# Gated cross-attention and routed FFN on one core: scores and PV of two head pairs per visit to the array

## The chip, the core and the metric

The kernel runs on one core of a Trainium2 chip. The core has a matrix engine (TensorE, PE in the rows), VectorE (DVE), ScalarE (ACT), GpSimd (POOL) and a queue that issues DMAs (SyncE, SP). Each engine takes its instructions strictly in the order in which the program lists them. Matrix products land in PSUM, which has eight banks of 128 x 512 fp32. The metric is the device time of one execution in microseconds; less is better.

## What is computed

Sixteen images, each with 256 tokens of 256 features, and a context of the same size.

```python
def _L0_xattn_ref(keys, queries, values, Wq, Wk, Wv, Wo):      # keys = values = ctx, queries = layernorm(x)
    q = jnp.einsum('bsd,hde->bhse', queries, Wq)                # 16 heads of 64
    k = jnp.einsum('bsd,hde->bhse', keys, Wk)
    v = jnp.einsum('bsd,hde->bhse', values, Wv)
    scores = jnp.einsum('bhqe,bhke->bhqk', q, k) / 8            # causal mask, softmax
    out = jnp.einsum('bhqk,bhke->bhqe', attn, v)
    return concat @ Wo
def _L0_ffn_ref(x, w_router, W_qkv, W_out, g1, g2, W1, W2, W3):
    scores = x @ w_router
    _, idx = jax.lax.top_k(scores, 128)                         # 128 of 256 tokens
    h = rmsnorm(x_sel, g1)
    # small causal attention: 16 heads of 16 over the 128 chosen tokens
    h2 = rmsnorm(x_sel + x_attn, g2)
    x_ff = jax.nn.silu(h2 @ W1.T) * (h2 @ W2.T) @ W3.T          # inner width 682
    return x.at[idx].set(x_sel + x_attn + x_ff)
x = x + tanh(g_xattn) * xattn(ctx, layernorm(x), ctx)
x = x + tanh(g_ffn) * ffn(layernorm(x))
```

## The kernel before

The main loop runs over images; one turn is one image. The order of the instructions on every engine is written out by hand. In turn `i` the cross attention of image `i` is mixed with two parts of the FFN: the routing and small attention of image `i-1` (`F1` to `F7`) and the rest of image `i-2` (`F8` to `F15`). Turn 0 also turns the weights of the FFN round (22 `weight_unit`s: transposes on PE, a rounded copy by ACT, the remainder by DVE). After turn 14 comes a tail with the attention of image 15 and the FFN of images 14 and 15. There, `warm` puts spare transposes between steps.

The 16 heads are handled as 8 pairs. For pair `p`:

- `proj` makes q and k in bank `bkQK` (12 products of 256 columns), DVE copies them to `qkF` (`qk_copy`).
- `scores` multiplies q by k for both heads. A head has 64 rows, so head 0 uses rows 0 to 63 of the array and head 1 rows 64 to 127, at the same time, each into a bank of its own (`bkS`). For each head the second 128 queries meet 256 keys and the first 128 queries 128.
- `mask_min` (DVE) masks and takes the row minimum, `exp` (ACT) exponentiates, `recip` (DVE), `normalise` (POOL, one instruction for each of four blocks). All this stands in `pm`, which has one place for an even and one for an odd pair.
- `p_T0` and `p_T1` transpose the probabilities into `bkO` (4 and 2 transposes); `p0_copy` (ACT) and `p1_copy` (DVE) take them out.
- `pv` multiplies by v. The result has 64 rows, so the two heads use the left and the right 64 columns of the array at the same time. `o_hi_` (ACT) and `o_lo_` (DVE) take it out of `bkO` as a rounded part and a remainder. `wo` multiplies four pairs by Wo (24 products of 256 columns).

`product` makes three products for each chunk (high by high, high by low, low by high), each at 128 x 128 of the array. A product with fp32 operands (`scores`, `pv`, the small scores `F6`, the small PV `F8`) is recorded as two matmuls. `F6` makes the scores of 16 small heads of 16 rows; head group `r` stands at rows `32r`. `F6(b, 0)` does groups 0 and 1 into `bkB` and `bkA`, and later in the turn `F6(b, 1)` does 2 and 3 into the same banks. `F8` uses four groups of 32 columns of the array. `F12` makes the gate and the up projection in three pieces of 228, 228 and 226 columns, each piece both products in bank `bkC`.

What runs side by side in the array is the important point here: in a visit to `scores` the array is cut in two by rows, in a visit to `pv` in two by columns, in `F6` by rows of 32, in `F8` by columns of 32, and everything else uses it whole.

Of the kernel before, what the change touches and what calls it, by code (L numbers as in the profile page):

```python
# [30 lines left out]
P = 128  # L31
# [10 lines left out]
FCH = [(0, 228), (228, 228), (456, DFF - 456)]  # L42
# [18 lines left out]
def build(nc, x, ctx_in, g_xattn, g_ffn, Wq, Wk, Wv, Wo, w_router, W_qkv, W_out, g1, g2, W1, W2, W3, out):  # L61
    with ExitStack() as es:
# [31 lines left out]
        with nc.sbuf_tensor("raw", [P, 8 * 1024], F32) as raw_head:  # L94
# [19 lines left out]
        qkF = sb("qkF", [P, 2, S])  # L114
        pm = sb("pm", [P, 2, 768])
        p0F = sb("p0F", [P, 2, S])
        p1F = sb("p1F", [P, 2, P])
# [16 lines left out]
        h = sb("h", [P, D])  # L134
# [16 lines left out]
        r1X = sb("r1X", [P, 1536], F32R)  # L151
# [14 lines left out]
        gX = r1X[:, :].rearrange("p (s c n) -> p s c n", s=2, c=NF)  # L166
# [13 lines left out]
         fx_lo, fsca, fky, ft1, fot, out_d, w3z, gz) = [s[n] for n in names]  # L180
# [66 lines left out]
        def score_banks(b, g):  # L247
            if b == B - 1 and g == 1:
                return bkS[:, 0, :], bkS[:, 1, :]
            return bkB[:, :], bkA[:, :]  # L250

        def f_scores(b, r):
            if b == B - 1 and r >= 2:
                return pm[:, r % 2, 0:512].rearrange("p (t k) -> p t k", t=4)
            return sf[:, r % 2, :, :]

        def gate_bank(b, j):
            if b == B - 1 and j > 0:
                return bkS[:, j - 1, :]
            return bkC[:, :]  # L260
# [8 lines left out]
        def _(eng):  # L269
# [42 lines left out]
            load_rows(w1_raw, W1, w_in5)  # L312
            eng.wait_ge(up, last_unit[4] + 1)
# [4 lines left out]
            def iteration(i):  # L318
                if i + 1 < B:
# [11 lines left out]
        def _(eng):  # L331
# [50 lines left out]
            def zero_g_rest(b):  # L382
                if b == 0:
                    eng.wait_ge(ul, NU)
                    eng.memset(gb[:, DFF:NF * P], 0.0).then_inc(gz, 1)

            def f_norm(b, r):
# [3 lines left out]
                eng.tensor_tensor(f_scores(b, r), f_scores(b, r), w, ALU.mult).then_inc(fnm, 1)  # L391
# [1473 lines left out]
```

## Time and profile before

| what | value |
|---|---|
| time, median of 3 runs | 1028.29 us (1027.77 to 1028.36) |
| the profiled execution, its own time | 1027.84 us |
| its span in the trace | 1026.1 us |
| around the span | 1.7 us |
| PE busy | 1009.1 us, 98% of the span |
| DVE, ACT, POOL busy | 67%, 63%, 41% |
| granted TensorE clock | 1.00 of full speed |

An engine is busy while an instruction of it is open in the trace. The instructions of PE overlap in its pipeline, so a duration of one matmul says little; what counts is the distance from the start of one to the start of the next.

### The profile page before, as it was taken

The page shows a single profiled execution, that of the slowest core. Times are in us where ns is not written, and L with a number is a line of the kernel's source. Part 1 is how long each engine was busy: PE and PEld are TensorE (multiplying, and loading weights), DVE is VectorE, ACT ScalarE, POOL GpSimd, SP SyncE. Part 2 cuts the span into 40 slices and gives each one's busy share as a digit, 9 for nine tenths or more (in the row PEclk, how much of TensorE's full clock was granted, in tenths as well). Part 3 has the DMA queues.
Part 4 walks back from the last instruction along what each step waited for, and adds up shares of the span by engine and source line. Part 5 has one row for each costly group of instructions (what it writes and reads, how often), then busy time and mean ns, then how long its engine had stood idle before and what let it go on. Part 6 is the DMA issues. An engine that isn't in the chain of part 4 may idle for free.

```text
span 1026.1 us, 24467 instructions
## 1 busy us (share of the span) xinstructions
PE 1009.1 (98%) x8784; PEld 883.8 (86%) x8784; DVE 688.6 (67%) x2983; ACT 646.1 (63%) x2258; POOL 416.9 (41%) x767
## 2 busy tenths in 40 slices
PE   7899999999999999999999999999999999999998
PEld 5788898888888888888888889888888888888897
DVE  5876686666768666676766667676666866667563
ACT  5765757566575756757566666757567575665642
POOL 3145453433535344253444435343343534424321
PEclk9999999999999999999999999999999999999999
DMA  9310100101010010100001010010101001000000
GB/s 242 102 32 1 32 2 2 43 1 43 1 43 2 2 43 1 42 2 23 21 2 42 2 42 2 2 42 2 42 2 43 2 1 43 1 22 1 2 12 22
DMA packets 34888, 25.82 MB, mean 25 GB/s; under 512 B 14588, under 2 KB 34512, under 8 KB 34768
## 3 DMA queue, kind: packets, MB, share of 16 engines
q1 hardware_dynamic: 34768, 24.26, 8.0%
q8 instruction: 71, 1.16, 0.5%
q14 instruction: 49, 0.40, 0.1%
HBM read 20.06 MB, written 4.19 MB: 24 GB/s over the span
## 4 chain that ended last, share of the span: by engine, by line
PE 95%; DVE 2%; ACT 1%; issue 0%; POOL 0%; DMA 0%; ACTq 0%; DVEq 0%; POOLq 0%
PE bkQK L481 17%; PE bkW L481 17%; PE bkS L555 10%; PE bkC L481 9%; PE bkO L588 7%; PE bkA L481 4%; PE bkO L566 3%; PE bkB L681 3%; PE bkO L575 3%; PE bkO L567 3%; PE bkO L590 3%; PE bkQK L492 2%; PE bkB L701 2%; PE bkB L692 1%; PE bkA L692 1%; PE bkC L741 1%
## 5 line engine op out<-in xcount | busy, mean ns | idle before, releaser
L397 POOL TENSOR_SCALAR pm<-pm,ri 128x256 f32<-128x256 f32 (+1 forms) x512 | 212.4, 435 | 413.5 <-DVE ri L1408 413.5
L1061 ACT ACTIVATE pm<-pm,mn 128x256 f32<-128x256 f32 (+1 forms) x512 | 225.7, 446 | 20.3 <-DVE mn L1403 20.2
L1403 DVE CUSTOM_DVE_ANT_0 pm<-bkS,mask 128x256 f32<-128x256 f32 (+1 forms) x512 | 151.5, 352 | 1.1 <-PE bkS L555 1.1
L1037 ACT ACTIVATE p0F<-bkO 128x512 f32<-128x512 f32 x128 | 75.8, 592 | 98.3 <-PE bkO L567 97.6
L481 PE MATMUL bkQK<-zX,wqX 128*128 128x256 f32 x768 | 122.6, 295 | 1.3 <-DVE zX L1370 1.3
L555 PE MATMUL bkS<-qkF 64*128 64x256 f32 (+1 forms) x1024 | 118.2, 349 | 0.9 <-DVE qkF L1392 0.8
L481 PE MATMUL bkQK<-cX,wkX 128*128 128x256 f32 x768 | 112.9, 283 | 0.6 <-DVE wkX L1370 0.5
L555 PEld LDWEIGHTS bkS<-qkF 64*128 64x128 f32 x1024 | 88.2, 186 | 28.0 <-issue 16.6
L1370 DVE TENSOR_TENSOR oX<-bkO,oX 128x256 fp32r<-128x256 f32 x128 | 54.0, 422 | 85.2 <-ACT oX L1037 83.7
L1112 ACT ACTIVATE stage<-stage,mf 128x128 f32<-128x128 f32 x248 | 96.0, 391 | 17.7 <-DVE mf L1499 17.7
L1412 DVE COPY p1F<-bkO 128x256 f32<-128x256 f32 x128 | 53.2, 416 | 79.1 <-PE bkO L575 79.0
L1037 ACT ACTIVATE oX<-bkO 128x256 fp32r<-128x256 f32 x128 | 48.9, 382 | 89.8 <-PE bkO L590 89.6
L481 PE MATMUL bkW<-wvX,cX 128*128 128x512 f32 x384 | 103.3, 404 | 0.9 <-DVE wvX L1370 0.9
L481 PEld LDWEIGHTS bkQK<-cX,wkX 128*128 128x128 f32 x768 | 100.9, 191 | 1.1 <-issue 0.5
L391 POOL TENSOR_TENSOR stage<-stage,rif 128x512 f32<-128x512 f32 x62 | 64.6, 1042 | 91.1 <-DVE rif L1505 91.1
L481 PEld LDWEIGHTS bkQK<-zX,wqX 128*128 128x128 f32 x768 | 99.1, 189 | 2.3 <-DVE zX L1370 1.6
L481 PE MATMUL bkW<-woX,oX 128*128 128x256 f32 x768 | 99.5, 286 | 0.0
L1061 ACT ACTIVATION_READ_ACCUMULATOR pm<-pm,mn 128x1 f32 x512 | 97.9, 191 | 0.0
L481 PEld LDWEIGHTS bkW<-woX,oX 128*128 128x128 f32 x768 | 93.7, 191 | 0.4 <-DVE oX L1370 0.3
L1392 DVE COPY qkF<-bkQK 128x512 f32<-128x512 f32 x128 | 86.2, 674 | 3.5 <-PE bkQK L481 3.3
L588 PE MATMUL bkO<-p0F,vF 128*64 128x256 f32 x512 | 83.5, 404 | 2.0 <-issue 1.5
L481 PEld LDWEIGHTS bkW<-wvX,cX 128*128 128x128 f32 x384 | 67.4, 189 | 12.1 <-DVE wvX L1370 1.1
(201 smaller groups left out, 2097.9 us busy)
## 6 DMA issues: line engine op xcount, KB each, us to landing
xin<-in_x SPq DMA_DIRECT2D x16, 256.0 KB, 2.9
cin<-in_ctx SPq DMA_DIRECT2D x16, 256.0 KB, 3.2
x<-in_x SPq DMA_DIRECT2D x16, 256.0 KB, 3.6
out<-stage SPq DMA_DIRECT2D x16, 256.0 KB, 2.2
stage<-in_L_ffn_W SPq DMA_DIRECT2D x2, 640.0 KB
raw<-in_L_xattn_Wv SPq DMA_DIRECT2D x4, 256.0 KB, 4.1
raw<-in_L_xattn_Wo SPq DMA_DIRECT2D x4, 256.0 KB, 3.9
stage<-in_L_ffn_W_qkv SPq DMA_DIRECT2D x1, 768.0 KB, 5.9
```

The lines of the kernel that those rows point to most:

```text
L391: eng.tensor_tensor(f_scores(b, r), f_scores(b, r), w, ALU.mult).then_inc(fnm, 1)
L397: eng.tensor_scalar(blk[:, o:o + w], blk[:, o:o + w], ri[:, p % 2, j:j + 1], 1.0, ALU.mult, ALU.mult).then_inc(nm, 1)
L481: mm = eng.matmul(dst, lhs(a), rhs(c), start=(start and k == 0), stop=(stop and k == n - 1))
L555: mm = eng.matmul(bkS[:, hh, o:o + w], qkF[r, 0, qt * P:(qt + 1) * P], qkF[r, 1, 0:w], start=True, stop=True)
L588: eng.matmul(bkO[r, 0:S], vF[:, half, 0, cols], p0F[:, hh, :], start=True, stop=False)
L1037: eng.activation(dst, src, ACT.Copy).then_inc(done, 1)
L1061: eng.activation(blk[:, o:o + w], blk[:, o:o + w], ACT.Exp, bias=mn[:, p % 2, j:j + 1], scale=-1.0, accum_out=sm[:, p % 2, j:j + 1]).then_ ...
L1112: eng.activation(f_scores(b, r)[:, t, :], f_scores(b, r)[:, t, :], ACT.Exp, bias=mf[:, hd:hd + 1], scale=-1.0, accum_out=sumf[:, hd:hd + 1 ...
L1370: eng.tensor_tensor(dst, src, f32(hi), ALU.subtract).then_inc(done, 1)
L1392: eng.tensor_copy(qkF[:, :, :], bkQK[:, :].rearrange("p (a s) -> p a s", a=2)).then_inc(qk_cp, 1)
L1403: eng.tensor_tensor_reduce(blk[:, o:o + w], src, mask[:, 2 * P - w:2 * P], 1.0, 3e38, ALU.add, ALU.min, mn[:, p % 2, j:j + 1]).then_inc(sm ...
L1412: eng.tensor_copy(p1F[:, :, :], bkO[:, S:2 * S].rearrange("p (h q) -> p h q", h=2)).then_inc(p1_cp, 1)
```

## The change

`scores` of two pairs are made in one visit, in four banks (`bkS` has four now), and so are the two `pv` (each pair in its half of `bkO`). `p_T1` is one visit of four transposes for two pairs, and `p1_copy`, `o_hi_` and `o_lo_` take 512 columns instead of twice 256. The FFN loses its banks `bkB` and `bkC`: its earlier steps use the score banks between two visits (the function `scored` makes them wait until the scores have been taken out), and `F1` uses `bkQK`; the steps `F8`, `F10`, `F11`, `F13`, `F14` and `F15` and the weight units share the one bank `bkA`. `F6` makes all 16 small heads in one visit on four row groups. The gate is made in two pieces of 342 and 340 columns. The order on all engines is written anew, and so are the counts of `warm`.

```diff
-FCH = [(0, 228), (228, 228), (456, DFF - 456)]
+FCH = [(0, 342), (342, DFF - 342)]
-        bkS = es.enter_context(nc.psum_tensor("bkS", [P, 2, 512], F32))
+        bkS = es.enter_context(nc.psum_tensor("bkS", [P, 4, 512], F32))
-        bkB = es.enter_context(nc.psum_tensor("bkB", [P, 512], F32))
-        bkC = es.enter_context(nc.psum_tensor("bkC", [P, 512], F32))
+        def scored(eng, i, p):
+            if i < B:
+                eng.wait_ge(smk, i * 32 + 4 * p + 4)
...
             def scores(b, p):
-                need(eng, smk, 32, b, 4 * p)
+                need(eng, smk, 32, b, 4 * p - 4)
+                if p < 2 and b >= 2:
+                    eng.wait_ge(fpf, 4 * (b - 2) + 2 * p + 2)
+                elif p in (2, 3) and b >= 2:
+                    eng.wait_ge(fgl, 2 * (b - 2) + p - 1)
+                elif p == 4 and b >= 1:
+                    eng.wait_ge(fxs, b)
+                    eng.wait_ge(fptc, b)
+                elif p == 5 and b >= 1:
+                    eng.wait_ge(fqk_cp, 2 * b)
+                    eng.wait_ge(fv_cp, 2 * b)
+                elif p >= 6 and b >= 1:
+                    eng.wait_ge(fsm, 16 * (b - 1) + 8 * (p - 5))
...
-            def p_T1(b, p):
+            def p_T1(b, q):
+                eng.wait_ge(p0_cp, b * 8 + 2 * q + 2)
+                for p in range(2):
+                    for hh in range(2):
+                        o = (2 * p + hh) * P
+                        mm = eng.transpose(bkO[:, o:o + P], pm[:, p, 256 + hh * S + P:256 + (hh + 1) * S], ident[:, :])
...
             def weight_unit(k):
-                if k >= 2:
-                    eng.wait_ge(ul, k - 1)
-                bank = (bkA, bkB)[k % 2]
+                if k >= 1:
+                    eng.wait_ge(ul, k)
+                bank = bkA
...
-            def F6(b, g):
+            def F6(b):
+                scored(eng, b + 1, 5)
                 for t in range(4):
-                    for r, bank in ((2 * g, even), (2 * g + 1, odd)):
+                    for r in range(4):
                         rows = slice(32 * r, 32 * r + 16)
-                        mm = eng.matmul(bank[:, t * P:(t + 1) * P], qkT[rows, 0, t, :], qkT[rows, 1, t, :], start=True, stop=True)
+                        mm = eng.matmul(bkS[:, r, t * P:(t + 1) * P], qkT[rows, 0, t, :], qkT[rows, 1, t, :], start=True, stop=True)
             def F7(b, r):
                 eng.wait_ge(fnm, b * 4 + r + 1)
+                scored(eng, b + 1, 6 + r // 2)
...
             def F13(b, k):
                 if k == 0:
-                    eng.wait_ge(fgl, b * 3 + 3)
+                    eng.wait_ge(fgl, b * 2 + 2)
-                elif b < B - 1:
+                else:
                     eng.wait_ge(fg_lo, b * 2 + 1)
```

On PE, in the loop, this is where `pv` and `scores` stand around the gate products (`L481` of before is `L497` of after). Before, from the Wo products of the last image on:

```order
L481 MATMUL bkW<-woX,oX 128x256 x24
L588 MATMUL bkO<-p0F,vF 64x256 x2
L590 MATMUL bkO<-p1F,vF 64x128 x2
L555 MATMUL bkS<-qkF 128x256 x2
L555 MATMUL bkS<-qkF 128x128 x2
L716 MATMUL bkC<-ident,stage 128x128 x2
```

Each visit of `pv` (`L588`, `L590`) and `scores` (`L555`) is for one pair, and whole-array work comes right after. After the change, behind the gate products (`L497` with `w1X`, `w2X`), the first `v_proj` and `F1`:

```order
L775 MATMUL bkA<-ident,stage 128x128 x4
L585 MATMUL bkS<-qkF 128x256 x2
L585 MATMUL bkS<-qkF 128x128 x2
L585 MATMUL bkS<-qkF 128x256 x2
L585 MATMUL bkS<-qkF 128x128 x2
L622 MATMUL bkO<-p0F,vF 64x256 x2
L624 MATMUL bkO<-p1F,vF 64x128 x2
L622 MATMUL bkO<-p0F,vF 64x256 x2
L624 MATMUL bkO<-p1F,vF 64x128 x2
L775 MATMUL bkA<-ident,stage 128x128 x2
```

Two `scores` and two `pv` now stand side by side; of the eight pairs of a turn, pairs 6 and 7 alone have their `scores` apart.

On ACT, in the loop, this is what stands between the exponentials of pair 4 and the copy of the transposed small q (`qkT`), after the change:

```order
L1075 ACTIVATE pm,sm<-pm,mn 128x256
L1075 ACTIVATE pm,sm<-pm,mn 128x128
L1051 ACTIVATE oX<-bkO 128x512
L1051 ACTIVATE vF<-bkW 128x512
L1075 ACTIVATE pm,sm<-pm,mn 128x256
L1075 ACTIVATE pm,sm<-pm,mn 128x128
L1075 ACTIVATE pm,sm<-pm,mn 128x256
L1075 ACTIVATE pm,sm<-pm,mn 128x128
L1122 ACTIVATE qkT<-bkS 128x512
L1051 ACTIVATE p0F<-bkO 128x512 x2
```

The first two rows are the end of pair 4, then follow the output of pairs 2 and 3, a v block, and pair 5. Before, one pair's four exponentials stood between such copies, never eight. DVE has, in the same place, the masks of pairs 4 and 5, and behind them:

```order
L1364 TENSOR_TENSOR oX<-bkO,oX 128x512
L1386 COPY qkF<-bkQK 128x512
L1402 RECIPROCAL ri<-sm 128x4
L1487 COPY qkT<-bkS 128x512
L1402 RECIPROCAL ri<-sm 128x4
L1423 SCALAR_TENSOR_TENSOR x<-bkW,tg,x 128x512
```

So the reciprocal of pair 4 stands behind the copy of pair 6's q and k.

## Rows read from the trace of the kernel before

**Rows 1.** The page: busy time of the engines.
```profile
PE 1009.1 (98%) x8784; PEld 883.8 (86%) x8784; DVE 688.6 (67%) x2983; ACT 646.1 (63%) x2258; POOL 416.9 (41%) x767
```

**Rows 2.** Stretches: length, busy PE, PEld, DVE, ACT, POOL, clock: one turn; image 15.
```profile
118.50:179.20 60.70, 60.70 (x537) 53.44 (x535) 41.41 (x185) 39.86 (x144) 26.39 (x48) 1.00 0.01 2
...
907.60:975.60 68.00, 67.31 (x602) 57.51 (x600) 42.59 (x188) 42.57 (x149) 25.77 (x49) 1.00 0.04 13
```

**Rows 3.** The chain that ended last, in order of time: two F8 visits.
```profile
122.20 1.01 PE bkB L701 x32
...
851.00 1.01 PE bkB L701 x32
```

**Rows 4.** PE in order of time (start, us): pv and scores; then whole-array work.
```profile
551.92 0.65 PE L588 MATMUL bkO<-p0F,vF 128*64 128x256 f32 x4
...
552.72 0.92 PE L555 MATMUL bkS<-qkF 64*128 64x256 f32 x8
...
553.04 0.38 PE L555 MATMUL bkS<-qkF 64*128 64x256 f32 x2
...
553.57 0.98 PE L481 MATMUL bkA<-woutX,hX 128*128 128x256 f32 x6
...
505.98 1.63 PE L481 MATMUL bkW<-wvX,cX 128*128 128x512 f32 x6
507.45 0.82 PE L481 MATMUL bkC<-w1X,h2X 128*128 128x228 f32 x6
...
508.79 0.27 PE L566 MATMUL bkO<-ident,pm 128*128 128x128 f32 x1
508.90 0.27 PE L567 MATMUL bkO<-ident,pm 128*128 128x128 f32 x1
```

**Rows 5.** PE in order of time: F6 of row groups 2 and 3.
```profile
536.14 0.37 PE L681 MATMUL bkB<-pf 16*128 16x128 f32 x1
536.14 0.37 PE L681 MATMUL bkA<-pf 16*128 16x128 f32 x1
...
537.23 0.92 PE L555 MATMUL bkS<-qkF 64*128 64x256 f32 x8
```

**Rows 6.** PE in order of time: six products of 256 columns, and what follows.
```profile
518.21 0.88 PE L481 MATMUL bkB<-wqkvX,hX 128*128 128x256 f32 x6
518.92 0.38 PE L575 MATMUL bkO<-ident,pm 128*128 128x128 f32 x2
```

**Rows 7.** DVE, ACT and POOL in order of time: softmax of a pair.
```profile
553.67 0.42 DVE L1403 CUSTOM_DVE_ANT_0 pm<-bkS,mask 128x256 f32<-128x256 f32 x1
...
533.46 0.51 ACT L1061 ACTIVATE pm<-pm,mn 128x256 f32<-128x256 f32 x1
...
535.63 1.63 POOL L397 TENSOR_SCALAR pm<-pm,ri 128x256 f32<-128x256 f32 x4 [3.16 <-DVE ri L1408]
```

**Rows 8.** DVE: a pair's four masks, first and last; groups (busy us, mean ns).
```profile
531.78 0.41 DVE L1403 CUSTOM_DVE_ANT_0 pm<-bkS,mask 128x256 f32<-128x256 f32 x1
...
532.88 0.08 DVE L1403 DVE_READ_ACCUMULATOR2_ANT mn<- 128x1 f32 x1
...
L1392 DVE COPY qkF<-bkQK 128x512 f32<-128x512 f32 x128 | 86.2, 674 | 3.5 <-PE bkQK L481 3.3
...
L1499 DVE CUSTOM_DVE_ANT_0 stage<-bkB,mask 128x128 f32<-128x128 f32 x124 | 28.5, 286 | 20.6 <-PE bkA L681 20.6
```

**Rows 9.** One weight unit in order of time, PE and DVE; all units together.
```profile
44.40 0.63 PE L617 MATMUL bkA<-ident,stage 128*128 128x128 f32 x4
...
45.79 0.75 DVE L1570 SCALAR_TENSOR_TENSOR w1X<-bkA,gains,w1X 128x512 fp32r<-128x512 f32 x1
...
L617 PE MATMUL bkA<-ident,stage x30: 270/273/329, 34.1 to 61.7; 128*128 128x128 f32 x30
```

**Rows 10.** The chain that ended last, in order of time: last Wo products, F1.
```profile
975.63 3.12 PE bkW L481 x24
...
983.28 0.38 PE bkB L627 x2
```

More of the change, by code:

```diff
@@ L664, in F5 @@
                 eng.wait_ge(fv_cp, b * 2 + 2)
-                for a, bank, done in ((0, bkA, f5q), (1, bkB, f5k)):
+                scored(eng, b + 1, 4)
+                for a, bank, done in ((0, q_bank(b), f5q), (1, k_bank(b), f5k)):
                     for t in range(4):
@@ L824, in _ @@
-            prep_Tc(1)
-            weight_unit(20)
-            p_T0(0, 6)
+            p_T0(0, 3)
+            weight_unit(3)
+            p_T1(0, 1)
+            weight_unit(4)
+            scores(0, 4)
+            weight_unit(5)
+            v_proj(0, 1, 1)
+            weight_unit(6)
+            proj(0, 6)
+            weight_unit(7)
+            pv(0, 2)
+            weight_unit(8)
+            pv(0, 3)
+            weight_unit(9)
+            scores(0, 5)
+            weight_unit(10)
+            wo(0, 0)
@@ new lines, in _ @@
+            weight_unit(11)
+            p_T0(0, 4)
+            weight_unit(12)
+            proj(0, 7)
+            p_T0(0, 5)
+            weight_unit(13)
+            prep_Tx(1)
+            p_T1(0, 2)
+            weight_unit(14)
+            scores(0, 6)
+            scores(0, 7)
+            weight_unit(15)
+            prep_Tc(1)
+            weight_unit(16)
+            pv(0, 4)
+            pv(0, 5)
+            weight_unit(17)
+            proj(1, 0)
+            weight_unit(18)
+            v_proj(1, 0, 0)
@@ L918, in _ @@
-            v_proj(B - 1, 0, 1)
+                prep_Tc(i + 1)
+                scores(i, 7)
+                proj(i + 1, 0)
+                F7(i - 1, 1)
+                F7(i - 1, 2)
+                v_proj(i + 1, 0, 0)
+                p_T0(i, 6)
+                proj(i + 1, 1)
+                p_T0(i, 7)
+                v_proj(i + 1, 0, 1)
+                F7(i - 1, 3)
+                p_T1(i, 3)
+            scores(B - 1, 0)
+            scores(B - 1, 1)
+            F8(B - 3)
+            pv(B - 2, 6)
@@ L971, in _ @@
[L971 to L985 removed]
+            p_T1(B - 1, 0)
+            F13(B - 3, 0)
+            v_proj(B - 1, 1, 1)
@@ new lines, in _ @@
+            scores(B - 1, 2)
+            scores(B - 1, 3)
+            pv(B - 1, 0)
+            pv(B - 1, 1)
+            F13(B - 3, 1)
+            proj(B - 1, 4)
+            F2(B - 2)
+            F14(B - 3)
+            p_T0(B - 1, 2)
+            F3(B - 2)
+            proj(B - 1, 5)
+            p_T0(B - 1, 3)
+            F4(B - 2)
+            p_T1(B - 1, 1)
+            scores(B - 1, 4)
+            scores(B - 1, 5)
+            pv(B - 1, 2)
+            pv(B - 1, 3)
+            F5(B - 2)
@@ new lines, in _ @@
+            proj(B - 1, 6)
+            p_T0(B - 1, 4)
+            F6(B - 2)
+            p_T0(B - 1, 5)
+            proj(B - 1, 7)
+            p_T1(B - 1, 2)
+            scores(B - 1, 6)
+            scores(B - 1, 7)
+            wo(B - 1, 0)
+            F7(B - 2, 0)
+            F7(B - 2, 1)
+            F15(B - 3)
+            pv(B - 1, 4)
+            pv(B - 1, 5)
+            F7(B - 2, 2)
+            F7(B - 2, 3)
+            warm(1, 128, 'p_T0 15 6')
+            p_T0(B - 1, 6)
+            F8(B - 2)
@@ L1016, in _ @@
             F8(B - 1)
[L1017 to L1018 removed]
+            warm(8, 128, 'F10 15')
             F10(B - 1)
@@ L1145, in weight_hi @@
                 w = dst.shape[-1]
-                bank = (bkA, bkB)[k % 2]
+                bank = bkA
                 if k == 0:
@@ L1558, in weight_lo @@
                 w = dst.shape[-1]
-                bank = (bkA, bkB)[k % 2]
+                bank = bkA
                 eng.wait_ge(uh, k + 1)
```

1013 lines of the change are left out of this document (430 added, 583 removed).

## The prediction, made before the changed kernel ran

> **What bounds the kernel now.** I read the page first: PE is busy for 98% of the span, every other engine for 67% or less [rows 1]. Then the stretches: in a turn of the loop PE is busy for all of its 60.70 us, DVE for 41.4, ACT for 39.9 and POOL for 26.4, and the granted clock is 1.00, the 2.4 GHz level [rows 2]. So in the loop PE waits for nobody, and the others wait for PE. Then the chain that ended last: from the F8 visit of turn 2 to that of turn 14 are twelve turns in 728.8 us, 60.73 us a turn [rows 3]. The loop has 14 turns. To be faster, a turn must hold less PE time; to be slower, PE must begin to wait.
>
> Last I read PE in order of time, where only distances between starts count. In a visit to scores the first step takes 0.32 us, from 552.72 to 553.04 [rows 4]. What is left until 553.57 is 0.53 us, for one more step of 256 columns and two of 128. A transpose of 128 columns takes 0.11 us, from 508.79 to 508.90 [rows 4], and at 0.11 us for each 128 columns these need 0.43. So a visit costs 0.85 us for 0.64 us of work: 0.10 where the array is entered cut in two, 0.10 where it is left. A visit to pv lasts 0.80 us, from 551.92 to 552.72 [rows 4], for as many columns: 0.16 for entering and leaving, which with 0.10 on leaving is 0.05 on entering. Entering whole-array work again costs another 0.05 to 0.10, which I take from the same family (the first of a run starts as the first of scores does, or as the first of pv). A switch between cuts thus costs 0.15 to 0.20 us, while the engine counts as busy.
>
> The Trainium skill, "TensorEngine Tiling (Array Packing)", section Key Properties, says that changing the tiling mode drains the engine. By this rule, the trace agrees, with 0.10 us on leaving; the page gives no time for it.
>
> **The change part by part, for one turn.**
>
> *Fewer switches.* Before, a turn enters scores 8 times, pv 8, F6 twice, F8 once, and whole-array work 9 times: 28 switches. After, it enters scores 5 times (pairs 0 and 1, 2 and 3, 4 and 5, then 6, then 7), pv 4 times, F6 and F8 once each, whole-array work 6 times: 17. Saved are 3 for scores at 0.20, 4 for pv at 0.15, one for F6 at 0.20 and 3 into whole-array work at 0.15 to 0.20: 1.9 us. Both ends: 11 at 0.15 are 1.65, 11 at 0.20 are 2.2. The work within the visits stays.
>
> *F6 on four row groups.* One of the two visits lasts from 536.14 to 537.23, 1.09 us, and its two groups' matmuls start together [rows 5]: eight steps of 0.11 us, and 0.2 for the switch. If four groups start together too, the 16 heads need one such visit instead of two. The nearest row is F8, on four column groups: 32 matmuls in 1.01 us [rows 3], which is eight steps of four. Saved 0.87 us beside the switch already counted. From below: if four row groups take turns by twos, nothing. I take the 0.87, because F8's matmuls are as many and as long.
>
> The same page, Theoretical Speedup, allows up to 4 times; "TensorE: Matmul & The Clock Gate", Measured speedup vs the span model, has 3.07 times for four row groups of 512 columns. By an estimate from that figure (32 matmuls at 0.11 us are 3.5 us one by one, over 3.07) the visit would be 0.26 us longer, some 4 us in all. No run here shows it yet.
>
> *The gate.* Six by six products of 228 columns take 1.34 us, from 507.45 to 508.79, 0.112 each [rows 4]. A product of 256 columns takes 0.118 (six in 0.71) [rows 6], one of 512 at most 0.245 (six in 1.47) [rows 4]. In between, 342 columns cost 0.16. So 36 at 0.112 are 4.0 us, 24 at 0.16 are 3.8: saved 0.2; the bounds are 0 and 0.4.
>
> *Everything else on PE* is the same work: p_T1 has 16 transposes a turn either way, and the order alone moves. Sum: 1.9 + 0.87 + 0.2 = 3.0 us a turn, 57.7 instead of 60.7, 42 us for 14 turns. Bounds 1.65 and 3.5.
>
> **What the new order may give back.** Before, a pair's softmax had one visit's distance to the next. Now two come at once, and I walk the dependence at the two tightest places. The links: scores to first mask 0.95 us (552.72 to 553.67), exponentials to POOL 2.17 (533.46 to 535.63), of which some 1.8 are ACT, then POOL for 1.63 [rows 7]; four masks 1.1 us, a copy of 512 columns 0.67 [rows 8]. On PE a proj is twelve products of 0.118 (1.4 us), Wo 24 of them (2.9), a transpose 0.11.
>
> First place, pairs 4 and 5, from the start of their scores. PE: scores 1.5, pv of pairs 2 and 3 1.4, F5 0.9, proj 1.4, Wo 2.9, so p_T0 of pair 4 is due at 8.1. The masks of pair 4 end at 2.1, its exponentials run to 3.2. But its reciprocal stands behind the copy of pair 6, which can't start before proj ends at 5.3 plus 0.2: copy to 6.1, reciprocal 6.3, POOL 6.4 to 8.0. Just in time. Pair 5: ACT is held by the output copy until pv has ended (3.1), then output, v, four exponentials to 6.1; reciprocal 7.0, behind V5; POOL 8.0 to 9.7. PE, after p_T0, F6 (1.1) and a switch, is there at 9.75. So at both, slack is about nothing.
>
> Second place, F6. DVE reads a small head in 0.23 us (28.5 for 124) [rows 8], four groups in 3.7, whatever PE does; before, they came in two portions. From the start of F6: masks of three groups 1.3 to 4.0, p1_copy to 4.6, qk_copy to 5.3, masks of pair 6 to 6.4. F7 needs the banks of pair 6. PE gets there after F6 1.1, p_T0 0.4, proj 1.4, p_T1 0.4, prep_Tx 0.5, scores 0.85 and pv 1.4: 6.2. It waits 0.2; queued behind F7 are F15 and prep_Tc, and with these scores of pair 7.
>
> With the 0.2 at F7 and links that I know to 0.05 us in each of four double visits, I charge 0.5 us of waits a turn; bounds nothing and 2. That leaves 2.5 a turn, 35 us.
>
> **Turn 0.** The 22 weight units had two banks, now one. A unit of 512 columns runs from its transposes at 44.40 to the end of DVE's part at 46.54, 2.1 us [rows 9]; a smaller one needs about 1.5. With two banks one unit ran beside the next: bkA had its transposes from 34.1 to 61.7 [rows 9], and one more unit came after that in bkB, so 28 us, 1.3 a unit. With one bank, four of 2.3, four of 1.4 and fourteen of 1.6 are 37 us for the chain alone, beside exponentials on ACT. PE has about 30 us of work between the first and the last, as it also takes on proj and v of image 1. The chain costs 37 to 41 - 30, before it was 28 for 25: so 4 to 8 us more. Fewer switches give 0.7 back. I take +5; bounds +1 and +9.
>
> **Image 15 and the end.** The attention part, 68.0 us [rows 2], saves a turn's 3 to 5 us. The end is a chain of single steps. F1 of image 15 started 7.65 us after the last Wo products [rows 10]. In the new DVE queue both gate pieces of image 14, which wait for 3.1 + 3.8 us of PE, stand ahead of V0b, so F1 comes at about 9.8: +2.2. F13's second part waits until DVE has emptied bkA: +0.7. Together I take -1; bounds -4 and +3.
>
> **Sum** against the profiled execution's own 1027.84 us: -35 + 5 - 1 = -31, so 996.8. The median is 0.45 higher than that execution; I predict 997.
>
> **The rivals.**
>
> *No waits.* All slack holds and turn 0 costs little: -42 + 2 - 3 = -43, 985. For it: PE never waited in 60.7 us before [rows 2]. Against: slack is zero or less in three places above.
>
> *Waits take half.* 1.5 us a turn: 1011. The Trainium skill, "Trainium Kernel Development and Optimization", Best Practices, warns that tiling speeds up TensorE but not the emptying of PSUM. The second place is this mechanism: DVE's reads, 3.7 us for 16 heads plus pair 6, would set the time of F7.
>
> *Four row groups run two by two.* +0.87 in 15 images: 1010. For it: only two were ever seen together by rows [rows 5]. Against: F8's four.
>
> *Slower.* The softmax of the second pair of a double visit sets the turn. It decides from (42 - 4) / 14 = 2.7 us of waits a turn; if each of the four double visits waits 0.9, 3.6 us a turn, it is 1028 + 12 = 1040. For it: ACT has eight exponentials, 3.6 us, behind a copy that waits for pv. Against: ACT, DVE and POOL stay below 72% of a turn of 57.7 us.
>
> **How the numbers follow.** Likeliest, waits of 0.2 to 1 us a turn, 989 to 1004: 0.55. No waits, or still faster: 0.17. Half lost: 0.15. Row groups by twos: 0.05. Slower: 0.07. No difference: 0.01. 984 to 1014 leaves out a part of the first rival and of the half-lost, and the slower ones, together under 0.2. About 0.2% is what a measurement of this kernel can tell from no change. Faster 0.91, same 0.02, slower 0.07.
>
> **What would show it.** A turn between two F8 visits of 57.7 to 58.7 us; one scores block of two pairs of 1.5 us, with 0.64 between the two pairs' starts at the second; one F6 block near 1.1 us with matmuls of four banks starting together; PE waits below 1 us a turn, at p_T0, F7 and F6; a first to last weight unit of 37 us or more. I am wrong if scores of two pairs side by side still pay 0.85 each, if F6 stays at 2 us, or if PE waits for POOL or DVE by microseconds in each turn.

## The result and the profile after

The changed kernel takes 1000.32 us (median of 4 runs, 999.37 to 1000.93); the kernel before takes 1028.17 us beside it. The ratio is 0.9729, 95% interval 0.9712 to 0.9746. The forecast was 997, range 984 to 1014. The profiled execution took 1000.47 us, its span is 998.7 us.

The page of the profile, busy time of the engines, as in [rows 1]:

```profile
PE 977.5 (98%) x8634; PEld 872.1 (87%) x8634; DVE 688.4 (69%) x2823; ACT 633.2 (63%) x2178; POOL 418.7 (42%) x766
```

PE lost 31.6 us of busy time and the span 27.4; DVE and POOL do nearly the same work as before, ACT 12.9 us less. The stretch of one turn, from one F8 visit to the next (columns as in [rows 2]):

```profile
478.57:536.80 58.23, 58.16 (x524) 52.32 (x523) 41.65 (x175) 38.28 (x134) 25.93 (x47) 1.00 0.06 19
```

PE in order of time, the starts of the F8 visits of turns 2 and 14 (start, length, operation):

```profile
129.17 0.32 PE L742 MATMUL bkA<-pf,vfz 128*32 128x128 f32 x4
...
827.97 0.32 PE L742 MATMUL bkA<-pf,vfz 128*32 128x128 f32 x4
```

Twelve turns take 698.8 us, 58.23 a turn, where [rows 3] give 60.73. That is 2.50 us a turn, 35.0 us in 14 turns. As in [rows 4] and [rows 5], PE in order of time around pairs 4 and 5 and around F6:

```profile
509.43 1.58 PE L585 MATMUL bkS<-qkF 64*128 64x256 f32 x16
510.93 0.65 PE L622 MATMUL bkO<-p0F,vF 128*64 128x256 f32 x4
...
512.38 1.09 PE L709 MATMUL bkS<-ident,stage 128*128 128x128 f32 x8
...
517.63 0.27 PE L599 MATMUL bkO<-ident,pm 128*128 128x128 f32 x1
...
518.16 1.17 PE L723 MATMUL bkS<-qkT 16*128 16x128 f32 x32
519.26 0.33 PE L599 MATMUL bkO<-ident,pm 128*128 128x128 f32 x1
```

Only distances between starts count. Scores of two pairs take 1.50 us (2 x 0.85 before), two pv 1.45 (2 x 0.80 before), and the one visit to F6 takes 1.10 us for all 16 heads, where each of two visits took 1.09. The gate:

```profile
488.60 1.19 PE L497 MATMUL bkS<-w1X,h2X 128*128 128x342 f32 x6
489.63 1.11 PE L497 MATMUL bkS<-w2X,h2X 128*128 128x342 f32 x6
...
492.46 0.39 PE L497 MATMUL bkW<-wvX,cX 128*128 128x512 f32 x1
```

24 products take 3.86 us, 0.161 each (0.157 behind the first six).

The start and the end lost something. The weight units (as the last row of [rows 9]), and two pieces of the chain that ended last (as [rows 10]; start, length, operation):

```profile
L651 PE MATMUL bkA<-ident,stage x52: 252/273/473, 34.5 to 76.0; 128*128 128x128 f32 x46, 42*128 42x42 f32 x4, 128*42 128x128 f32 x2
```
```profile
944.42 3.08 PE bkW L497 x24
...
954.50 0.43 PE bkO L664 x2
...
987.46 0.48 PE bkA L775 x4
...
989.36 0.43 PE bkA L775 x2
```

The units take 41.5 us from the first start to the last; in the trace of before all of them took 28.5. From the last Wo products to F1 of image 15 it is 10.1 us (7.65 before), and the two parts of F13 of image 15 stand 1.9 us apart. To the first scores of image 1 the changed kernel has lost 6.6 us (76.15 against 66.65, less 2.9 us of PE work that it now does ahead of them). With 35.0 won in the loop and 27.4 in the span, 1.0 is lost in image 15 and the end.

One thing in turn 0 is new: the granted clock. Stretches of PE (length, then busy PE, PEld, DVE, ACT, POOL, then the clock):

```profile
34.00:38.00 4.00, 1.96 (x15) 1.34 (x14) 2.58 (x7) 2.32 (x5) 3.75 (x9) 1.00 0.01 2
38.00:40.00 2.00, 1.81 (x8) 1.08 (x8) 0.48 (x1) 1.17 (x3) 0.00 (x0) 0.54 0.00 0
...
42.00:44.00 2.00, 2.00 (x11) 1.60 (x12) 0.61 (x2) 0.36 (x1) 0.00 (x0) 0.50 0.00 0
```

PE was busy for half of 34 to 38 us, and from 38 to 45 us it ran at 0.50, the 1.2 GHz level.

### The profile page after: what moved, and what is told of

It is laid out like the page before. It is cut to its first block, busy times and chain, and to the rows that moved or that the text cites. A ratio compares the mean times of both kernels' runs of the same rounds, so it can differ in the third digit from the quotient of the medians.

```text
span 998.7 us, 24173 instructions
## 1 busy us (share of the span) xinstructions
PE 977.5 (98%) x8634; PEld 872.1 (87%) x8634; DVE 688.4 (69%) x2823; ACT 633.2 (63%) x2178; POOL 418.7 (42%) x766
## 4 chain that ended last, share of the span: by engine, by line
PE 85%; DVE 10%; ACT 3%; POOL 1%; issue 1%; DMA 0%; ACTq 0%; DVEq 0%; POOLq 0%
PE bkQK L497 16%; PE bkW L497 16%; PE bkS L497 9%; PE bkS L585 7%; PE bkA L497 5%; PE bkO L622 5%; PE bkO L599 3%; PE bkS L732 3%; PE bkO L609 3%; PE bkO L600 3%; PE bkQK L508 2%; DVE pm L1397 2%; DVE perm L1464 2%; PE bkO L624 2%; PE bkS L723 2%; PE bkA L742 2%
## 5 line engine op out<-in xcount | busy, mean ns | idle before, releaser
L497 PE MATMUL bkQK<-zX,wqX 128*128 128x256 f32 x768 | 120.6, 293 | 2.0 <-DVE qkF L1386 1.4
L497 PE MATMUL bkQK<-cX,wkX 128*128 128x256 f32 x768 | 112.8, 283 | 0.3 <-DVE cX L1364 0.3
L585 PE MATMUL bkS<-qkF 64*128 64x256 f32 (+1 forms) x1024 | 106.2, 341 | 0.2 <-DVE mf L1495 0.2
L497 PEld LDWEIGHTS bkQK<-zX,wqX 128*128 128x128 f32 x768 | 100.4, 189 | 6.4 <-DVE qkF L1386 2.0
L497 PE MATMUL bkW<-wvX,cX 128*128 128x512 f32 x384 | 104.2, 406 | 1.1 <-ACT vF L1051 1.1
L585 PEld LDWEIGHTS bkS<-qkF 64*128 64x128 f32 x1024 | 85.1, 187 | 19.8 <-issue 13.7
L497 PEld LDWEIGHTS bkQK<-cX,wkX 128*128 128x128 f32 x768 | 101.0, 191 | 0.5 <-DVE cX L1364 0.5
L1128 ACT ACTIVATE stage<-stage,mf 128x128 f32<-128x128 f32 x256 | 98.9, 390 | 3.0 <-DVE mf L1495 3.0
L497 PE MATMUL bkW<-woX,oX 128*128 128x256 f32 x768 | 97.8, 284 | 0.0
L497 PEld LDWEIGHTS bkW<-woX,oX 128*128 128x128 f32 x768 | 94.4, 192 | 0.3 <-DVE oX L1364 0.2
L1406 DVE COPY p1F<-bkO 128x512 f32<-128x512 f32 x64 | 44.1, 690 | 64.8 <-PE bkO L609 63.3
L622 PE MATMUL bkO<-p0F,vF 128*64 128x256 f32 x512 | 80.4, 392 | 0.4 <-issue 0.2
L497 PEld LDWEIGHTS bkW<-wvX,cX 128*128 128x128 f32 x384 | 68.4, 190 | 13.0 <-ACT vF L1051 1.3
L386 POOL TENSOR_TENSOR r2X<-stage,r2X 128x512 fp32r<-128x512 f32 x16 | 20.7, 1296 | 126.7 <-ACT r2X L1051 126.7
L599 PE MATMUL bkO<-ident,pm 128*128 128x128 f32 x256 | 64.5, 279 | 3.5 <-POOL pm L412 2.9
```

What stands on the lines that cost most here:

```text
L497: mm = eng.matmul(dst, lhs(a), rhs(c), start=(start and k == 0), stop=(stop and k == n - 1))
L585: mm = eng.matmul(bkS[:, 2 * (p % 2) + hh, o:o + w], qkF[r, p % 2, 0, qt * P:(qt + 1) * P], qkF[r, p % 2, 1, 0:w], start=True, stop=True)
L599: eng.transpose(bkO[:, hh * S:hh * S + P], blk[:, hh * P:(hh + 1) * P], ident[:, :])
L622: eng.matmul(bkO[r, o:o + S], vF[:, half, 0, cols], p0F[:, p % 2, hh, :], start=True, stop=False)
L1128: eng.activation(sf[:, r, t, :], sf[:, r, t, :], ACT.Exp, bias=mf[:, hd:hd + 1], scale=-1.0, accum_out=sumf[:, hd:hd + 1]).then_inc(fex, 1)
L1406: eng.tensor_copy(p1F[:, :, :, :], bkO[:, :].rearrange("p (c h q) -> p c h q", c=2, h=2)).then_inc(p1_cp, 1)
```

## The experiments

Twelve runs were made, eleven with an edit of the changed kernel and one (run 9) of the changed kernel again. In each diff, "-" is the changed kernel, and "..." stands for lines left out. A turn is the distance of the F8 visits of turns 2 and 14, over 12. `A13` and `V13` are the parts of step F13 on ACT and DVE, and so for the other numbers: after F13 and F3, A takes a rounded part out of the bank and V the remainder. `V5` (DVE) copies the transposed small k. For F14 DVE comes first: the first instruction of `V14` adds the product to the row, `A14` rounds the sum, and the second instruction of `V14` makes the remainder.

### 1. F6 in two rounds

```diff
-                for t in range(4):
-                    for r in range(4):
+                for g in range(2):
+                    for t in range(4):
+                        for r in (2 * g, 2 * g + 1):
```

> The changed kernel, with F6's 32 small-score matmuls in two rounds (row groups 0 and 1 for all four t, then 2 and 3) instead of four groups side by side; the same matmuls, banks and waits. Theory A (four row groups really run together, and PE time is what a turn costs): the F6 block goes from 1.10 to about 1.97 us and the turn from 58.23 to 59.1, so 0.87 x 16 images = 14 us more, 1014. Rival B (the visit to F6 hides behind the softmax chain: the copies behind it are due at fixed times, so that PE would only wait less later): the block gets longer, the turn by less than 0.3 us, under 1005. Rival C (groups go by twos in any case): no change at all.

Measured: 1007.55 us (ratio to before 0.9804, 0.9791 to 0.9817), 7.2 us more than the changed kernel; 58.79 us a turn. PE in order of time:

```profile
523.27 1.72 PE L724 MATMUL bkS<-qkT 16*128 16x128 f32 x32
524.92 0.33 PE L599 MATMUL bkO<-ident,pm 128*128 128x128 f32 x1
```

A narrow look at the first 0.03 us of the block shows how many start together, here and in the changed kernel:

```profile
523.27 0.38 PE L724 MATMUL bkS<-qkT 16*128 16x128 f32 x2
```
```profile
518.16 0.39 PE L723 MATMUL bkS<-qkT 16*128 16x128 f32 x4
```

The block grows from 1.10 to 1.65 us, and the turn by all of it, 0.56. So four row groups do run together, and PE time there is the turn's time: theory A holds, rivals B and C fall. The size was off: 0.55 for 0.87. The start times of the 32 matmuls, read one by one, show why. The first round's steps start at 523.27, 523.48 and then each 0.11 us up to 524.15, eight in all; the second round's eight start from 523.83 on, when three steps of the first round have yet to start. By these starts, groups 2 and 3 were free and didn't wait for the queue of groups 0 and 1, though their matmuls stand behind them in the program.

### 2. Double visits split

```diff
                 scores(i, 4)
-                scores(i, 5)
                 pv(i, 2)
+                scores(i, 5)
                 pv(i, 3)
```
(and the same for `scores(i, 2)`, `scores(i, 3)`, `pv(i, 0)`, `pv(i, 1)`)

> The changed kernel, with the double visits of pairs 2 and 3 and of pairs 4 and 5 split in the loop: scores of one pair, PV of one pair, scores of the other, PV of the other. Same matmuls, two more entries into scores' cut and two more into PV's cut a turn. Theory A (a switch costs 0.15 to 0.20 us of PE time): 2 x 0.20 + 2 x 0.15 = 0.7 us a turn, 58.23 to 58.9, 10 us in all, 1010. Rival B (back to back visits gain from something else than the switch, such as the longer distance between a copy and its use, and the split gives back nothing): within 1 us of 1000.3. Rival C (the second pair of a double visit is late and the split relieves DVE and ACT): faster than 1000.

Measured: 1005.92 us (0.9783, 0.9769 to 0.9796), 5.6 more; 58.63 us a turn, 0.40 more. PE in order of time, pairs 2 and 3, and what follows up to F2:

```profile
497.46 0.92 PE L585 MATMUL bkS<-qkF 64*128 64x256 f32 x8
498.32 0.65 PE L622 MATMUL bkO<-p0F,vF 128*64 128x256 f32 x4
...
499.12 0.92 PE L585 MATMUL bkS<-qkF 64*128 64x256 f32 x8
499.97 0.65 PE L622 MATMUL bkO<-p0F,vF 128*64 128x256 f32 x4
...
500.77 0.44 PE L775 MATMUL bkA<-ident,stage 128*128 128x128 f32 x2
...
503.16 0.88 PE L497 MATMUL bkQK<-cX,wkX 128*128 128x256 f32 x6
503.88 2.27 PE L497 MATMUL bkA<-w3X,pfX 128*128 128x256 f32 x18
505.99 0.28 PE L678 MATMUL bkS<-r2X,perm 128*128 128x256 f32 x1
```

The four visits take 3.31 us (497.46 to 500.77) instead of 2.96, so two switches cost 0.35 us: 0.20 for scores, 0.15 for pv, as the prediction took them. At pairs 4 and 5 the same 0.35 (and 0.05 at the first scores) lengthens the turn. But at pairs 2 and 3 it doesn't: the products of k ahead of F14 take 0.72 us here and 0.94 in the changed kernel, F14 2.11 and 2.23, so that F2 starts 24.97 us behind F8 against 24.95. In the changed kernel F14 was waiting 0.34 us for DVE's second part of the gate (V13), as its own trace shows, PE and then DVE:

```profile
500.35 0.88 PE L497 MATMUL bkQK<-cX,wkX 128*128 128x256 f32 x6
501.30 2.39 PE L497 MATMUL bkA<-w3X,pfX 128*128 128x256 f32 x18
503.52 0.63 PE L678 MATMUL bkS<-r2X,perm 128*128 128x256 f32 x4
...
500.85 0.39 DVE L1364 TENSOR_TENSOR pfX<-bkA,pfX 128x256 fp32r<-128x256 f32 x1
```

V13 ends at 501.24, and F14 starts at 501.30. The profile gives no idle time of PE there; the wait shows as a distance that is too long.

### 3. Reciprocal of pair 4 late

```diff
-                recip(i, 4)
                 V5(i - 1)
+                recip(i, 4)
                 recip(i, 5)
```

> The changed kernel, with one change in DVE's queue of the loop: the reciprocal of pair 4 stands behind V5 (0.66 us) instead of ahead of it. PE's program is the same. It tests the forecast that the softmax of pairs 4 and 5 has no slack. Theory A (slack about nothing; PE just arrives as POOL ends): POOL starts pair 4 at 516.5 instead of 515.8 in the turn read, p_T0 of pair 4 starts 0.5 to 0.65 us later, and all of it lengthens the turn: 58.23 to about 58.8, 7 to 9 us in all, 1008. Rival B (there is slack of half a microsecond or more, hidden by order): no change within 1 us. Rival C (F6, p_T0 of pair 5 and F7 each wait again): more than 0.65 us a turn, over 1010.

Measured: 1008.26 us (0.9806, 0.9793 to 0.9820), 7.9 more; 58.80 us a turn, 0.57 more. POOL of the changed kernel in order of time, PE of this one, and its waits (total, times, longest):

```profile
515.83 3.28 POOL L412 TENSOR_SCALAR pm<-pm,ri 128x256 f32<-128x256 f32 x8 [3.16 <-DVE ri L1402]
```
```profile
522.45 0.33 PE L599 MATMUL bkO<-ident,pm 128*128 128x128 f32 x1 [0.34 <-POOL pm L412]
```
```profile
PE bkO L599 <- POOL pm L412: 7.7, 18, 1.1
```

In the changed kernel POOL ends pair 4 at 517.5 and pair 5 at 519.1, and PE starts their transposes at 517.63 and 519.26 without a wait. A delay of 0.66 us on DVE comes out as 0.57 on PE: there is no slack beyond 0.1. PE waits once a turn (14 more waits than the 4 it had), at p_T0 of pair 4 alone.

### 4. Weight units on two banks

```diff
+        def unit_bank(k):
+            return bkA if k % 2 == 0 else bkS[:, 2, :]
+
+        def pair_bank(b, p):
+            return 0 if b == 0 and p >= 4 else 2 * (p % 2)
...
             scores(0, 6)
-            scores(0, 7)
             weight_unit(15)
             prep_Tc(1)
             weight_unit(16)
+            scores(0, 7)
```

> The changed kernel, with the 22 weight units of turn 0 on two banks again (bkA and one of the four score banks; pairs 4 to 7 of image 0 use the other two score banks, so the scores of pair 7 come 1 us later as a visit of their own). The loop is unchanged. Theory A (turn 0 lost 5 to 7 us because each unit must wait for DVE to empty the one bank): first to last unit from 41.4 back to about 35 us, the time 4 to 6 us shorter, 995. Rival B (the units are held by ACT's and DVE's queues, where exponentials, masks and copies stand between them, and not by the bank): first to last unit stays at 40 to 42 us and the time within 1.5 us of 1000.3.

Measured: 997.47 us (0.9705, 0.9692 to 0.9719), 2.9 less. The units, by bank:

```profile
L661 PE MATMUL bkA<-ident,stage x30: 270/273/330, 35.5 to 70.0; 128*128 128x128 f32 x30
...
L661 PE MATMUL bkS<-ident,stage x22: 253/273/330, 35.7 to 72.0; 128*128 128x128 f32 x16, 42*128 42x42 f32 x4, 128*42 128x128 f32 x2
```

First to last is 36.5 us, 5 less, as theory A has it. Of these 5, some 2 didn't reach the time: scores of pair 7 waited 1.3 us for the masks of pair 6, and the first unit started 1.0 us later than in the changed kernel's profile (in this run's execution the granted clock was 0.50 from 28 to 30 us; more on that in run 10). The first F8 visit comes 3.3 us earlier (125.91 against 129.17).

### 5. F14 behind F2

```diff
+                F2(i - 1)
                 if i > 1:
                     F14(i - 2)
-                F2(i - 1)
```

> The changed kernel, with F14 of the image before last behind F2 instead of ahead of it, in the loop alone; same work. When the double visits were split, a turn grew by 0.35 us at pairs 2 and 3, but PE was back on the changed kernel's time at F2 (24.97 against 24.95 us behind F8): what stands ahead of F14 there took 0.34 us less. So F14 waits 0.34 us a turn for DVE's second part of the gate (V13), hidden in the starts of the products before it. Theory A: F2 (0.69 us) covers the wait; the turn goes from 58.23 to 57.9, 4.4 us in 13 turns, 996. Rival B: the wait is handed on (F3, which waits for ACT's copy behind F2, or p_T0 of pair 2), no change. Rival C: the later F14 holds bkA, so that a step behind it waits: slower by up to 2 us.

Measured: 997.67 us (0.9707, 0.9693 to 0.9720), 2.7 less; 58.05 us a turn, 0.18 less.

```profile
498.04 0.88 PE L497 MATMUL bkQK<-cX,wkX 128*128 128x256 f32 x6
498.76 0.63 PE L678 MATMUL bkS<-r2X,perm 128*128 128x256 f32 x4
...
501.59 0.27 PE L599 MATMUL bkO<-ident,pm 128*128 128x128 f32 x1
...
503.68 0.28 PE L599 MATMUL bkO<-ident,pm 128*128 128x128 f32 x1
...
504.35 0.47 PE L497 MATMUL bkS<-wqkvX,hX 128*128 128x512 f32 x1
```

The products of k now take 0.72 us, and p_T0 of pair 2 comes 0.30 earlier behind F8. But the p_T0 ahead of F4 takes 0.50 or 0.67 us from turn to turn instead of 0.36: F4 waits for the copies behind F3, which stand behind A14 and V14, and these come later now (V3 ends at 504.20, F4 starts at 504.35). Half of the gain is handed on; A and B are each half right.

### 6. Second part of F13 in another bank

```diff
+        def gate_t_bank(b, k):
+            return bkW if k == 1 and b >= B - 2 else bkA
```
(and the two parts of F13 side by side on PE for images 14 and 15, with new counts of `warm`)

> The changed kernel, with the second part of F13 of images 14 and 15 in bank bkW instead of behind the first part in bkA; its transposes then need not wait until ACT and DVE have emptied bkA. Theory A (the prediction's 0.7 us for this wait at the very end): F13 to F14 of image 15 goes from 3.43 us back to about 2.4, 1.0 us off the time, 999.3; image 14's part gains nothing. Rival B: ACT's and DVE's two copies follow one another anyway and bound it: less than 0.3 us.

Measured: 1000.50 us (0.9731, 0.9718 to 0.9744), no difference in the time. In the trace F13 to F14 of image 15 takes 2.38 us from start to start instead of 3.43, and from the last F8 visit to the end it is 21.15 us instead of 22.1: theory A's 1.0 us is there. But the edit also lost 0.4 us ahead of it: from the F8 visit of image 14 to that of image 15 it is 39.4 us (937.27 to 976.65) instead of 39.0 (937.60 to 976.56). The 0.6 us left is less than what single executions differ by in turn 0 (run 9), so the time can neither show nor deny it.

### 7. Image 15 first in the end

```diff
+            V0b(B - 1)
+            V1(B - 1)
+            V2(B - 1)
             V12(B - 2, 0)
-            V12(B - 2, 1)
-            V0b(B - 1)
-            V13(B - 2, 0)
-            V1(B - 1)
```
(and on PE F13, F14 and F15 of image 14 behind F4, F6 and F8 of image 15, ACT's parts to match, and the second part of F13 in a bank of its own as in run 6, though for image 14 in a score bank)

> The changed kernel with the bank edit of F13, and with image 15's steps ahead of image 14's gate in the end: V0b and V1 of image 15 ahead of both V12 of image 14, F13 of 14 behind F4 of 15, F14 of 14 in the gap behind F6 of 15, F15 of 14 behind F8 of 15 (in bkO). Theory A (the prediction's +2.2 us: F1 of image 15 is late because the gate of image 14 stands ahead of V0b): last Wo to F1 from 10.1 us back to about 7.7, F14 out of the way of F4 another 1.0, F13's bank 1.0: 4 us off, 996. Rival B: what is moved behind F4 and F6 comes due there, and the end is bound by it: under 2 us off.

Measured: 997.71 us (0.9704, 0.9691 to 0.9717), 2.6 less. The last Wo products start at 943.93 and F1 at 951.54, so the 10.1 us are 7.61 again, as before the change. Of the 4 us hoped for, 1.4 are missing. What was moved came due further on:

```profile
961.00:963.00 2.00, 1.13 (x11) 0.90 (x9) 1.48 (x3) 1.36 (x3) 0.00 (x0) 1.00 0.00 0
...
964.40:966.00 1.60, 1.60 (x17) 1.53 (x11) 1.47 (x13) 1.14 (x6) 0.00 (x0) 0.81 0.00 0
966.00:968.00 2.00, 2.00 (x12) 2.00 (x11) 1.36 (x13) 2.00 (x13) 1.04 (x1) 0.50 0.00 0
```

F6 of image 15 waits for V13 of image 14, 1.1 us more than in the changed kernel; PE idles there, and the granted clock then falls to 0.50, so that the moved F14 takes 3.28 us instead of 2.23 and F7 comes late.

### 8. All of these together

The edits of runs 4 to 7. In turn 0 the scores of pair 7 stand behind both `pv` of pairs 4 and 5, with the masks and output copies of ACT and DVE moved to match:

```diff
             pv(0, 4)
             pv(0, 5)
+            scores(0, 7)
             weight_unit(17)
```

> All of it together: two banks for the weight units (with the scores of pair 7 of image 0 behind pv of pairs 4 and 5, where they waited 1.3 us in the run with two banks), F14 behind F2, F13's bank and image 15 first. If the causes are apart from one another the savings add: 3.3 to 4.5 at the start, 4.4 in the loop, 4 at the end: 12 to 13 us less than the changed kernel, 988. If they share a wait, less than 9 us.

Measured: 991.85 us (0.9645, 0.9632 to 0.9658), 8.5 less than the changed kernel, and the fastest kernel of this study. Runs 4, 5 and 7 alone gave 2.9, 2.7 and 2.6, together 8.2: the causes are apart from one another, as far as sums of four can tell (run 6's edit is within run 7's). It isn't 12, because each alone gave less than was hoped.

### 9. The changed kernel again

> The changed kernel unaltered, on the chip that also runs the next three: the reference for differences of 1 to 2 us, and a look at whether turn 0 differs from one execution to the next. Of the changed kernel's profile, PE idles for 2.0 of the 4 us from 34 to 38 and then gets a granted clock of 0.50 from 38 to 45; in the run with F14 behind F2 the same instructions had 1.00 there and the first F8 came 1.13 us earlier. Expected: 999.3 to 1001, and some executions at either value.

Measured: 1000.32 us (0.9729, 0.9715 to 0.9744), from 999.33 to 1000.62. Its profiled execution is the one of 999.33:

```profile
34.00:38.00 4.00, 2.02 (x15) 1.36 (x13) 2.75 (x8) 2.16 (x5) 3.75 (x9) 1.00 0.01 2
38.00:40.00 2.00, 1.31 (x10) 1.01 (x10) 0.48 (x1) 1.32 (x3) 0.00 (x0) 1.00 0.00 0
```

The same program with the same idle time kept the full clock here; its first F8 visit comes at 127.94 instead of 129.17 us, and its units take 40.1 us instead of 41.5. The fall of the clock costs 1.2 us, and it is there in some executions only (the profiled ones of runs 5 and 11 kept the full clock too, with first F8 visits at 128.04 and 127.96).

### 10. Warming transposes in turn 0

```diff
             weight_unit(0)
+            warm(9, 6, 'weight_unit 1')
             weight_unit(1)
             p_T0(0, 2)
+            warm(5, 6, 'weight_unit 2')
             weight_unit(2)
             p_T0(0, 3)
+            warm(5, 6, 'weight_unit 3')
```

> The changed kernel, with 19 warming transposes added in turn 0, behind weight units 0, p_T0 of pair 2 and p_T0 of pair 3, where PE waits anyway. Theory A (after PE's idle time at 34 to 38 us the granted clock falls to 0.50 for some 7 us, and this is 1.1 us of turn 0's loss): clock 1.00 throughout 34 to 48, first F8 at 128.0 instead of 129.2, time 1.1 us shorter and with less spread. Rival B (turn 0 is bound by the chain of the units on ACT and DVE, which run at their own clocks): no change of the first F8 within 0.3 us.

Measured: 1000.00 us (0.9728, 0.9714 to 0.9743), no difference.

```profile
24.00:26.00 2.00, 0.87 (x6) 0.64 (x7) 0.01 (x1) 0.86 (x2) 0.39 (x2) 1.00 1.07 363
26.00:28.00 2.00, 2.00 (x16) 1.71 (x16) 1.29 (x2) 2.00 (x3) 0.00 (x0) 0.73 1.11 348
28.00:30.00 2.00, 2.00 (x12) 1.70 (x11) 2.00 (x12) 1.80 (x9) 0.00 (x0) 0.50 0.69 221
```

From 34 to 48 us the clock is 1.00 as expected, and the units take 40.4 us. But in this execution it had fallen earlier, at 27 us, behind another idle stretch (PE busy for 0.87 of 2 us). The first F8 visit is at 129.00. Of its four executions two have a mean clock of 1.0 and 999.5 us, two 0.998 and 1000.5: the same two values as without the warming. And since run 9 kept 1.00 from 34 to 48 us without them, this one trace doesn't show that the transposes did it. The first idle stretch stays as it was; covering both wasn't tried.

### 11. Reciprocal of pair 4 early

```diff
+                recip(i, 4)
                 qk_copy(i, 6)
-                recip(i, 4)
                 V5(i - 1)
```

> The changed kernel, with the reciprocal of pair 4 ahead of the copy of pair 6 in DVE's queue, so that POOL can start pair 4 some 1.7 us sooner: the reverse of the late reciprocal. Theory A (slack about nothing, but no wait either): p_T0 of pair 4 starts when PE gets there, as before; the turn stays at 58.23 within 0.05. Rival B (p_T0 of pair 4 and what follows waits a few tenths, which count as busy): the turn gets 0.1 to 0.3 us shorter, up to 4 us in all.

Measured: 1000.46 us (0.9734, 0.9718 to 0.9750); 58.245 us a turn. Theory A: the slack is zero but nothing waits, so that more slack brings nothing.

### 12. All edits, tuned once more

```diff
                 A2(i - 1)
+                A3(i - 1)
                 if i > 1:
                     A14(i - 2)
-                A3(i - 1)
```
(and V3 ahead of V14 on DVE; warming in turn 0 at run 10's places and one more, with other counts; other small moves in turn 0 and the end)

> All edits together with their new waits taken away: warming transposes in turn 0; weight unit 21 ahead of p_T1; in the loop the copies behind F3 (A3, V3) ahead of those behind F14 (A14, V14), since with F14 behind F2 the p_T0 ahead of F4 took 0.50 to 0.67 us instead of 0.36; at the end V13 of image 14 ahead of V5, and more warming transposes ahead of F6 of 15, where the run with image 15 first fell to a granted clock of 0.50, and fewer behind F14. Expected: start 3.5 to 4.5 us, loop 0.34 x 13 = 4.4, end 4: 12 us less than the changed kernel, 988.3. If the waits share a cause, 991 as before.

Measured: 1001.39 us (0.9740, 0.9726 to 0.9755), 13 us over the expectation and 9.5 slower than run 8. The turn is 59.00 us instead of run 8's 58.10, and the waits name the place:

```profile
PE bkO L615 <- ACT p0F L1073: 12.0, 13, 0.9
```
```profile
505.93 0.42 ACT L1073 ACTIVATE r2X<-stage 128x256 fp32r<-128x256 f32 x1 [0.88 <-DVE stage L1550]
506.26 0.58 ACT L1073 ACTIVATE p0F<-bkO 128x512 f32<-128x512 f32 x1
...
506.98 0.30 PE L615 MATMUL bkO<-ident,pm 128*128 128x128 f32 x1 [0.92 <-ACT p0F L1073]
```

In ACT's queue `p0_copy` of pair 2 stands behind A14 (the row at 505.93). With V14 behind V3, A14 now waits 0.88 us for the first instruction of V14, and the copy comes later with it; the next p_T0 waits 0.92 us in each of 13 turns. To cure a wait of 0.2 us, two queues were changed without asking who stands behind. The start and the end did what they should: the first F8 visit is at 124.49 us (126.05 in run 8), and that of image 15 comes 36.0 us behind that of 14 (36.7). A version with run 8's loop and this start and end wasn't tried.

## Why the prediction was right

**What bounds it.** PE's time in a turn, as forecast. Run 1 adds 0.55 us of PE time and the turn grows by 0.56.

**Fewer switches**, forecast 1.9 us, measured some 1.6. The three on scores are 0.60 and the four on pv 0.57, as forecast; the split of run 2 gives the same 0.35 for one of each. F6 and its switch save 1.08 (forecast 0.87 + 0.20, so 0.2 of it belongs here). The three entries into whole-array work are the weak term: 0.45 to 0.6 was forecast. The turn's 2.50 and the 0.34 us that F14 waits make 2.84 us of saved work; less 0.60, 0.57, 1.08 and the gate's 0.41, 0.2 is left for them; no run tests these entries by themselves.

**Four row groups.** All four run together: the 16 heads take eight steps, 1.10 us, and the rival by twos (1010) is dead by run 1. The Trainium skill, "TensorE: Matmul & The Clock Gate", Measured speedup vs the span model, has 3.07 times for four row groups of 512 columns. Here, 32 matmuls at 0.11 us one by one are 3.5 us, so the visit with its entry and exit is 3.2 times faster and the steps alone four times; the forecast of a visit longer by 0.26 us, drawn from that figure, did not come true.

**The gate**, forecast 0.2: the products fell from 4.27 to 3.86 us, 0.41 (read from the two traces; no run takes the gate back by itself). 0.16 for a product of 342 columns was right. The old ones were taken at 0.112 from a piece that stood in whole-array work, but their mean was 0.119, since a part of them came first after a cut.

**Waits**, forecast 0.5 us a turn, near as a sum (about 0.37) and wrong in their place, so that the nearness is luck. The two that were walked through came out link by link. Pair 4, from the start of its scores: reciprocal at 6.3 us, POOL 6.4 to 8.0, p_T0 at 8.2; pair 5: POOL to 9.7, PE there at 9.8. Slack zero and no wait, which runs 3 and 11 show from both sides. F7 takes 0.03 us longer, not 0.2. The wait that there is, F14 on V13, 0.34 us, wasn't looked at: only the double visits were walked, but DVE's queue was also rewritten around the gate. That the turn came out at just the 2.5 us forecast is luck in part: switches saved 0.3 less than forecast, the gate 0.2 more, and waits took 0.1 less.

**Turn 0**, forecast +5: 6.6 in the profiled execution, 5.4 in run 9's, where the clock did not fall. The chain of units is 40 to 41.5 us, forecast 37 to 41, and run 4 shows that the one bank is the cause of 5 us of it, of which about 3 reach the time. That PE's idle time could also lower its clock was not in the sum; it is 1.2 us in some executions.

**Image 15 and the end**, forecast -1: +1.0 by the remainder. The end chain was mis-sized in both its terms: F1 comes 2.5 us later (forecast 2.2; run 7 takes it back), the second part of F13 costs 1.0 (forecast 0.7; run 6). And the attention part saved less than 3 to 5 us: from F8 of image 13 to the last Wo products it is 58.2 us, which was 59.5 with 0.6 us less work, so 2.0. There p_T0 of pair 5 waits 0.95 us for POOL, the longest such wait behind turn 0. The three make +1.5, not +1.0; the 0.5 between them and the remainder is not accounted for.

The sum against the profiled execution: -35.0 in the loop (forecast -35), +6.6 and +1.0 at its two ends (forecast +5 and -1), where the 3.6 us over the forecast come from.

## What to carry to other kernels

When one engine is busy all the time, price an edit by the distance between starts on that engine, with and without the neighbour. A change of the cut costs 0.15 to 0.20 us here, and two more row groups in one visit cost nothing (1.10 us against 1.09). When queues are rewritten, walk every step whose producer moved, not only those that the edit is about; a wait of a few tenths can show as a long distance and not as idle time. Before you cure a small wait by moving an instruction on another engine, list what stands behind it in that queue: run 12 paid 0.9 us a turn for 0.2.

## What the runs showed of the hardware

- By their recorded starts, matmuls of row groups that were free started up to 0.32 us (three steps: 523.83 against 524.15) ahead of matmuls that stand before them in the program, for groups that were busy (run 1). So within TensorE the order of the program is not strictly the order of the starts.
- Entering and leaving a visit cost 0.20 us with the array cut in two by rows and 0.15 us cut in two by columns: the split of one double visit of each took 3.31 us instead of 2.96 (run 2). A visit on four row groups had eight steps of 0.11 us and 0.2 us beside them (1.10 us).
- The granted clock fell to 0.50 for about 3 to 7 us behind stretches in which PE idled for a part of the time (busy 1.96 of 4.00 us in turn 0, 1.13 of 2.00 us in run 7's end, 0.87 of 2.00 us in run 10). In the same program it fell in one profiled execution and not in another (2.02 of 4.00 us busy and 1.00 in run 9), and the two differ by 1.2 us at the first F8 visit.
